# Reordering the evacuations, exponentials and head outputs of a self-attention loop on Trainium2

## What was changed

On ScalarE the head's high part (`head_hi`) moves from the end of a turn of the loop to the start of the turn after it, ahead of the exponentials; the copy of `pt` moves from between the second and third exponential to between the fourth and fifth; the copy of the next item's keys (`kh_out`) moves from the middle of the exponentials to behind the last. On VectorE the low part of the head (`head_lo`) goes from the end of the item to between the fourth and fifth score tile of the next turn, `pt_out` from before the seventh tile to behind the eighth, and `qh_out` behind the first reciprocal. The low parts of nine staged weights go from VectorE to GpSimd, behind their high parts. TensorE's program is the same.

```diff
@@ -316,8 +316,11 @@
                 nc.gpsimd.tensor_tensor(t, t, rinv[:, 0:HB].unsqueeze(2).broadcast_to((P, HB, P)), ALU.mult)\
                     .then_inc(s_even, 1)
                 if PROJ_AT + i < G0:
-                    _, hi, _, cols = staged[PROJ_AT + i]
+                    _, hi, lo, cols = staged[PROJ_AT + i]
                     split_hi(PROJ_AT + i, hi, cols)
+                    pool.wait_ge(w_hi, PROJ_AT + i + 1)
+                    nc.gpsimd.tensor_tensor(lo, ring[:, slot_of(PROJ_AT + i), 0:cols], hi.bitcast(F32), ALU.subtract)\
+                        .then_inc(w_lo, 1)
                 if i >= ITEMS - 2:
 
                     for h in range(2 * (i - ITEMS + 2), 2 * (i - ITEMS + 2) + 2):
@@ -442,23 +445,31 @@
 
             kh_out(0)
             conv_hi(5)
+            def head_hi(i):
+                act.wait_ge(pv_mm, i)
+                p_ = (i - 1) % PAIRS
+                nc.scalar.activation(ot_r[:, (i - 1) % 2, 0, :], PVB[:, :], ACT.Identity,
+                                     bias=bvs[:, p_:p_ + 1]).then_inc(o_hi, 1)
+
             for i in range(ITEMS + 2):
+                if 2 <= i <= ITEMS:
+                    head_hi(i - 1)
                 for e in range(2):
-                    if e == 1 and i + 1 < ITEMS:
-                        kh_out(i + 1)
+                    if e == 1 and 1 <= i < ITEMS:
+                        pt_out(i)
                     if e == 1 and i == ITEMS - 1:
                         values_split(2, 3)
                     if i < ITEMS:
                         for b in range(HB):
                             k = 4 * e + b
-                            if k == 2 and i >= 1:
-                                pt_out(i)
                             act.wait_ge(s_max, 8 * i + k + 1)
                             t = sc[:, i % 2, e, b, :]
                             nc.scalar.activation(t, t, ACT.Exp, scale=-1.0, bias=nmx[:, i % 2, k:k + 1],
                                                  accum_out=sums[:, i % 2, k:k + 1]).then_inc(s_exp, 1)
                     elif i == ITEMS and e == 0:
                         pt_out(i)
+                if i + 1 < ITEMS:
+                    kh_out(i + 1)
                 if i == ITEMS + 1:
                     row_norm(0)
                     row_norm(1)
@@ -470,11 +481,8 @@
                 if i == ITEMS:
                     act.wait_ge(xv_mm, 1)
                     nc.scalar.copy(vals[:, 0, 0, :], J0[:, :]).then_inc(xv_sb, 1)
-                if 1 <= i <= ITEMS:
-                    act.wait_ge(pv_mm, i)
-                    p_ = (i - 1) % PAIRS
-                    nc.scalar.activation(ot_r[:, (i - 1) % 2, 0, :], PVB[:, :], ACT.Identity,
-                                         bias=bvs[:, p_:p_ + 1]).then_inc(o_hi, 1)
+                if i == ITEMS:
+                    head_hi(i)
                 if i % PAIRS == 0 and i < ITEMS:
                     for m in range(0, B, 2):
                         act.wait_ge(va_mm, i + m + 1)
@@ -735,34 +743,41 @@
             dve.wait_ge(mask_ld, 16)
             nc.vector.tensor_reduce(anyv[:], mask_u[:, :, :], AX_X, ALU.max).then_inc(any_rdy, 1)
             dve.wait_ge(any_rdy, 1)
+            def head_lo(i):
+                p_, u = (i - 1) % PAIRS, (i - 1) % 2
+                dve.wait_ge(o_hi, i)
+                nc.vector.scalar_tensor_tensor(ot_r[:, u, 1, :], PVB[:, :], bvs[:, p_:p_ + 1],
+                                               ot_r[:, u, 0, :].bitcast(F32), ALU.add, ALU.subtract)\
+                    .then_inc(o_lo, 1)
+
             for i in range(ITEMS + 2):
                 if i < ITEMS:
 
                     dve.wait_ge(s_mm, i + 1)
                     for k in range(8):
                         e, b = divmod(k, HB)
-                        if k == 6 and i >= 1:
-                            pt_out(i)
+                        if k == HB and i >= 2:
+                            head_lo(i - 1)
                         nc.vector.tensor_tensor_reduce(
                             sc[:, i % 2, e, b, :], S2[e][:, b * P:(b + 1) * P], causal[:], -1.0, BIG,
                             ALU.add, ALU.min, nmx[:, i % 2, k:k + 1]).then_inc(s_max, 1)
                 if i == ITEMS:
+                    head_lo(i - 1)
+                if 1 <= i <= ITEMS:
                     pt_out(i)
-                if i + 1 < ITEMS:
-                    qh_out(i + 1)
                 if i < ITEMS:
                     for e in range(2):
                         k = slice(4 * e, 4 * e + 4)
                         dve.wait_ge(s_exp, 8 * i + 4 * e + 4)
                         nc.vector.reciprocal(rinv[:, k], sums[:, i % 2, k]).then_inc(s_rcp, 1)
+                        if e == 0 and i + 1 < ITEMS:
+                            qh_out(i + 1)
                         if e:
 
                             dve.wait_ge(s_rcp, 2 * i + 2)
                             t = sc[:, i % 2, 1, :, :]
                             nc.vector.tensor_tensor(t, t, rinv[:, k].unsqueeze(2).broadcast_to((P, HB, P)),
                                                     ALU.mult).then_inc(s_odd, 1)
-                        if e == 0 and 1 <= i <= G0 - PROJ_AT:
-                            split_static(PROJ_AT + i - 1, PROJ_AT + i)
                         if e == 0 and ITEMS - HB <= i:
 
                             row = i - ITEMS + HB
@@ -778,12 +793,8 @@
                     nc.vector.scalar_tensor_tensor(yt_r[:, 1, t], Y[:, :], bos[:, 0:1],
                                                    yt_r[:, 0, t].bitcast(F32), ALU.add, ALU.subtract)\
                         .then_inc(y_lo, 1)
-                if 1 <= i <= ITEMS:
-                    p_, u = (i - 1) % PAIRS, (i - 1) % 2
-                    dve.wait_ge(o_hi, i)
-                    nc.vector.scalar_tensor_tensor(ot_r[:, u, 1, :], PVB[:, :], bvs[:, p_:p_ + 1],
-                                                   ot_r[:, u, 0, :].bitcast(F32), ALU.add, ALU.subtract)\
-                        .then_inc(o_lo, 1)
+                if i == ITEMS:
+                    head_lo(i)
                 if i % PAIRS == 0 and i < ITEMS:
                     for m in range(1, B, 2):
                         dve.wait_ge(va_mm, i + m + 1)
```

## What the kernel has to compute

```python
x = lax.conv_general_dilated(inputs, conv_w, ...) + conv_b
q, k, v = jnp.split(x, 3, axis=-1)                 # 8 blocks of 128 tokens, width 128
qh = jnp.einsum('btd,dhe->bthe', q, wq) + bq       # 16 heads of 64
kh = jnp.einsum('btd,dhe->bthe', k, wk) + bk
vh = jnp.einsum('btd,dhe->bthe', v, wv) + bv
scores = jnp.einsum('bqhe,bkhe->bhqk', qh * scale, kh)
scores = jnp.where(causal, scores, NEG_INF)
p = jax.nn.softmax(scores, axis=-1)
o = jnp.einsum('bhqk,bkhe->bqhe', p, vh)
o = jnp.einsum('bqhe,hed->bqd', o, wo) + bo
return o @ proj_w + proj_b
```

## The kernel as it stood

| Quantity | Before |
|---|---|
| median of 3 runs | 1064.66 us |
| profiled execution | 1062.64 us, span 1060.8 us |
| TensorE busy | 1023.6 us (96%) |
| VectorE busy | 812.1 us (77%) |
| ScalarE busy | 378.4 us (36%) |
| GpSimd busy | 147.0 us (14%) |
| one plain item, 96.98 to 103.25 us | 6.27 us: TensorE busy 5.49, VectorE 5.33, ScalarE 4.82, GpSimd 1.95 |
| mean granted TensorE clock | 0.994 |

### Its profile

One profiled execution on the slowest core, in us unless ns is written; L12 is line 12 of the kernel. 1 busy time (PEld: TensorE's weight loads), 2 busy tenths in 40 slices (PEclk: granted clock), 3 DMA queues, 4 the chain that ended last, 5 costly groups with the idle time before them and its releaser, 6 DMA issues.

```text
span 1060.8 us, 16675 instructions
## 1 busy us (share of the span) xinstructions
PE 1023.6 (96%) x5408; PEld 851.8 (80%) x5408; DVE 812.1 (77%) x2779; ACT 378.4 (36%) x1149; POOL 147.0 (14%) x127
## 2 busy tenths in 40 slices
PE   8998998889999999999999999999999999999896
PEld 7876676768888888888888888888888888888684
DVE  7338888887887788778877886887688768885767
ACT  3127777543333333233323333333333233333231
POOL 2602213422001100000000000000101010000000
PEclk9999999999999999999999999999999999999899
DMA  7101101111220112011201110121022102100002
GB/s 254 60 21 40 51 11 42 40 39 54 66 75 17 46 55 60 13 42 55 60 13 42 55 60 13 54 60 48 8 64 62 40 3 64 62 1 1 1 1 79
DMA packets 33028, 48.62 MB, mean 46 GB/s; under 512 B 5057, under 2 KB 12225, under 8 KB 32961
## 3 DMA queue, kind: packets, MB, share of 16 engines
q1 hardware_dynamic: 30096, 46.67, 14.4%
q10 hardware_dynamic: 2864, 1.22, 0.4%
HBM read 45.78 MB, written 2.10 MB: 45 GB/s over the span
## 4 chain that ended last, share of the span: by engine, by line
PE 72%; DVE 15%; ACT 8%; issue 3%; DMA 0%; SPq 0%; DVEq 0%; ACTq 0%
PE bank L979 21%; PE bank L980 20%; PE bank L981 20%; ACT sc L458 5%; PE bank L1201 5%; PE bank L1212 4%; DVE pt L848 4%; DVE sc L762 1%; ACT sc L528 1%; DVE r_q L878 1%; PE bank L987 1%; DVE r_q L784 1%; ACT kt L409 1%; DVE r_q L590 1%; DVE st L613 1%
## 5 line engine op out<-in xcount | busy, mean ns | idle before, releaser
L848 DVE STREAM_TRANSPOSE pt<-sc 32x128 f32<-32x128 f32 x1008 | 305.1, 303 | 15.0
L306 POOL TENSOR_TENSOR bm<-maskb,pb 128x512 f32<-128x512 bf16 x64 | 75.0, 1172 | 721.0 <-DVE nmx L829 696.9
L509 ACT COPY qt<-bank 128x512 f32<-128x512 f32 x64 | 37.6, 588 | 293.4 <-PE bank L981 293.4
L528 ACT ACTIVATE sc<-sc,nmx 128x128 f32<-128x128 f32 x256 | 99.8, 391 | 82.1 <-DVE nmx L829 82.1
L979 PE MATMUL bank<-r_q,r_c 128*128 128x512 f32 x256 | 105.5, 412 | 1.1 <-DVE r_q L590 0.5
L820 DVE TENSOR_TENSOR r_o<-bank,r_o 128x512 fp32r<-128x512 f32 x64 | 44.1, 690 | 80.4 <-ACT r_o L523 68.3
L979 PE MATMUL bank<-r_q,r_o 128*128 128x512 f32 x256 | 101.2, 395 | 4.4 <-DVE r_o L820 4.3
L979 PE MATMUL bank<-r_x,r_a 128*128 128x512 f32 x256 | 100.0, 391 | 1.5 <-ACT vals L435 0.8
L980 PE MATMUL bank<-r_q,r_o 128*128 128x512 f32 x256 | 100.6, 393 | 0.0
L981 PE MATMUL bank<-r_q,r_o 128*128 128x512 f32 x256 | 100.6, 393 | 0.0
L981 PE MATMUL bank<-r_q,r_c 128*128 128x512 f32 x256 | 100.3, 392 | 0.0
(11 more groups left out here) (162 smaller groups left out, 1878.8 us busy)
## 6 DMA issues: line engine op xcount, KB each, us to landing
ring<-in_xv SPq DMA_DIRECT2D x32, 256.0 KB, 2.7
ring<-in_xq SPq DMA_DIRECT2D x32, 256.0 KB, 2.9
ring<-in_xk SPq DMA_DIRECT2D x32, 256.0 KB, 2.7
ring<-in_xo SPq DMA_DIRECT2D x32, 256.0 KB, 2.9
ring<-in_ctx_t SPq DMA_DIRECT2D x8, 256.0 KB, 2.6
pb<-in_pos SPq DMA_DIRECT2D x32, 64.0 KB, 2.4
out_x<-acc SPq DMA_DIRECT2D x8, 256.0 KB, 2.0
vals<-in_conv_w SPq DMA_DIRECT2D x2, 768.0 KB, 8.8
```

What stands on the lines that cost most here:

```text
L306: nc.gpsimd.tensor_tensor(bm[:, q % 2, :, :], maskb[:, HB * n:HB * n + HB, :], pb[:, h, :].unsqueeze(1).broadcast_to((P, HB, P)), ALU.add)\
L509: nc.scalar.copy(qt[:], J0[:, :]).then_inc(xq_sb, 1)
L528: nc.scalar.activation(t, t, ACT.Exp, scale=-1.0, bias=nmx[:, 0, b:b + 1], accum_out=sums[:, 0, b:b + 1]).then_inc(xs_exp, 1)
L848: ins = nc.vector.transpose(pt[j * SQ:(j + 1) * SQ, 0, :].rearrange("p (b q) -> p b q", b=HB)[:, :, i * SQ:(i + 1) * SQ], scb[i * SQ:(i + ...
```

## A guess before measuring

The 16 items were taken as bound by a VectorE-ScalarE loop, 6.27 us per plain item, becoming 5.80. Gains of 3.3, 1.9 and 0.9 less 0.6 made 5.5, say 5 us: 1059.7 us, range 1056.5 to 1063.3.

## Measured

The kernel needs nearly the same time, 0.44% less.

The changed kernel takes 1059.22 us (median of 6 runs, 1058.51 to 1060.73) against 1064.38 us for the kernel before, measured beside it: a ratio of 0.9956 with a 95% interval of 0.9945 to 0.9967, so 3.5 to 5.9 us faster. The profiled spans are 1057.0 and 1060.8 us.

The account below looks back on a forecast made before the run.

Parts of the forecast that it names:

- the forecast's terms: Items 1 to 7 gain 3.3 us, item 8 loses 0.6, items 9 to 11 gain 1.9, items 12 to 14 0.9.
- The main cause: In plain items, a VectorE-ScalarE loop of 6.27 us becomes one through key copy and scores of 5.80 us.
- the trade: In plain items, the next scores can't start before the key copy, which takes 0.67 us.
- The size of the loop: Plain item: 0.32 + 3.57 + 0.67 + 0.1 + 1.14, that is 5.80 us against 6.27, 0.47 less.
- Item 8: Its product with the values starts about 1 us later behind the later pt copy, losing about 0.6 us.
- The later items: Items 9 to 11, with more VectorE work behind the item, give 1.9 us; items 12 to 14 about 0.9.
- GpSimd has room: GpSimd can take nine subtractions from VectorE; no separate gain in us was given.
- The strongest way to be slower: Head's high part waits for its product before the exponentials: items 6.5 us, kernel about 1068 us; slower by over 0.2%: 0.06.

## Review

### Why the prediction held, point by point

The forecast was a gain of about 5 us, to 1059.7 us; measured were 1059.22 us, and 3.5 to 5.9 us by the interval. The mechanism of the plain item was right. That the total came within 0.5 us is partly luck: the forecast's terms added up to 5.5 us, and the same terms measured 4.14 in the traces (2.66 - 0.60 + 1.46 + 0.62), every gain smaller than forecast.

**The main cause.** The forecast said that the old loop of an item, exponentials with the key copy among them and then VectorE's normalising and low part of the head, gives way to a new one: exponentials, key copy, scores, next tile. That is what happened, and it sets the outcome: a plain item fell from 6.27 to 5.88 us, the 5.88 being 0.33 + 3.58 + 0.68 + 0.09 + 1.20 read from the changed timeline. The new loop is shown as the bound by moving the key copy alone back among the exponentials: the item fell further to 5.45 us and the kernel to 1056.01 us (ratio to the kernel before 0.9931; the whole change has 0.9956).

**Each half is enough.** With only the heads' parts deferred an item took 5.72 us and the kernel 1056.52 us; with only the key and query copies made late it took 5.93 us and the kernel 1059.64 us. The kernel before took 1062.98 us beside these. The savings don't add: the late key copy fixes the loop at about 5.9 us whatever is taken off VectorE's tail. The whole change is therefore slower per item than its better half, by 5.88 - 5.72 = 0.16 us in a plain item. The forecast named the trade (the scores become serial behind the key copy) but didn't ask whether the head's deferral alone, whose loop adds up to about 5.6 us (0.32 to the first exponential, 4.14 of ScalarE, 0.23, and 0.88 of normalising), was shorter.

**The size of the loop.** The sum said 5.80 us, a gain of 0.47 per item; it was 0.39. The term that was too small is the one from the start of the scores to the first tile: 1.14 us, taken from the start of item 9 in the kernel before, was 1.20 in a plain item; the other 0.02 are roundings of the other terms. So items 1 to 7 gave 2.66 us and not 3.3. VectorE's normalising, forecast to end some 0.7 us before the scores, took 1.09 us instead of 0.88 and left 0.54 us of waiting: still beside the loop.

**Item 8.** The forecast charged it 0.6 us, since its product with the values would start about 1 us later behind a later pt copy, with the value products behind it. It lost 0.60 (10.48 to 11.08): the size was right, the reason mostly not. The product did start 3.19 us after the first tile (123.64 - 120.45) instead of 2.14 in the same item before (125.65 - 123.51). But 0.85 of these 1.05 us were there before it came to pt: TensorE began the projections that stand ahead of the product 0.74 us after the first tile (121.19), where before it had begun them 0.11 us ahead of the tile (123.40), since the scores now come just before the tile and no longer lie ready. The pt copy ended with the projections, and between them and the product stand 0.12 us of wait. With only the key and query copies late and the pt copies where they were, the product still started 2.92 us after the tile and the item took 10.81. From the product to the next scores TensorE then took 6.68 us where it had taken 7.13 with waits, which gave 0.45 back.

**The later items.** For items 9 to 11 1.9 us was estimated and 1.46 measured; for 12 to 14 0.9 and 0.62. Both were estimates without a chain worked out for each item. Items 12 to 14 now take 5.88 us each, 0.08 more than the forecast's loop, as the plain items do; that is 0.24 of the 0.28 missing. Item 9 takes 5.89 where it took 6.80. Items 10 and 11, which also project results, have another limit: each still takes 7.00 us (7.27 before), and TensorE works through each with one wait of 0.12 us, ahead of the product with the values. In the changed kernel's chain (start us, us, what), from the product with the values through the projection to the next scores:

```profile
140.60 1.09 PE bank L1123 x16
141.70 0.43 PE bank L990
...
143.28 1.09 PE bank L1084 x16
```

That the key copy is not what holds them is shown by the run with it back among the exponentials, where they took 7.01 and 7.00 us.

**Item 15 was left out of the sum.** It lost 0.46 us (6.31 to 6.77, up to the last pt copy), nearly all in one instruction: VectorE's normalising took 1.25 us instead of 0.80 while GpSimd made two low parts of weights beside it. The last pt copy follows the normalising's end by 0.75 us in both kernels. In the timeline before, and then in the changed kernel's:

```profile
178.36 0.80 DVE L762 TENSOR_TENSOR sc<-sc,rinv 128x512 f32<-128x512 f32 x1
```

```profile
173.26 2.95 POOL L330 TENSOR_TENSOR r_q<-ring,r_q 128x512 fp32r<-128x512 f32 x2
...
173.83 1.25 DVE L779 TENSOR_TENSOR sc<-sc,rinv 128x512 f32<-128x512 f32 x1
```

That the overlap lengthens it is read from the traces; no run took GpSimd's work away there.

**GpSimd has room.** This held: with the nine subtractions GpSimd was busy 21.40 of the 41.22 us of items 1 to 7, and the tile waited for the scores and not for it. But the move gained nothing that can be measured here: with the nine subtractions put back on VectorE an item took 5.89 us and the kernel 1058.73 us, the same ratio of 0.9956. Only item 9 noticed, 6.18 us against 5.89.

**The strongest way to be slower** was that the head's high part would wait for its product ahead of the exponentials and add its 0.67 us to the loop. It didn't: the product ended at 101.20, the high part started at 101.41 directly behind the key copy and took 0.68, and ScalarE still idled 1.06 us ahead of the next exponential.

**What stays open.** By medians the whole change is 5.2 us faster, by the traces 3.8; the interval of 3.5 to 5.9 holds both, and nothing here separates them. The profiled execution of the kernel before took 1062.64 us, 1.7 less than the median beside the changed kernel, and its median beside the four experiments was 1062.98; so the gain may be nearer the traces' figure. The later pt copies were never tried by themselves. The two best variants differ in their details (item 8 takes 10.67 us with the heads alone and 11.10 with the pt copies late as well), and were not joined. What is left to gain in a plain item is little as long as TensorE's program stays: of the 5.88 us of the changed kernel its own work is 5.35 (5.88 - 0.13 - 0.40), and the best variant's item takes 5.45.

### What to carry to other kernels

When work is moved out of a loop between two engines, write down every loop through the same work as a sum of durations, the new one too: here the key copy left the exponentials (0.57 us) and became the head of a chain through TensorE of 0.68 + 0.09 + 1.20 us. If two moves each take a piece out of the same loop, work out each alone, since one may make the bound that hides the other. Here the instruction whose result another engine needs next, the key copy, was better early, even inside a busy stretch (5.45 us an item against 5.88); the head's parts, whose result TensorE needs only in the next item, could go where their engines had time.

### What the runs showed of the hardware

In these traces, how long VectorE and GpSimd took for work in SBUF hung on which of them started first. VectorE's normalising (128x512 f32) took 0.69 us when it started 0.03 us ahead of GpSimd's subtraction, which then took 1.80 us (a subtraction of this size that started first took 1.27 in item 15 of the kernel before); the normalising took 0.88 in a plain item before, where GpSimd's cast had started 0.27 us earlier, 1.09 in the changed kernel, where the cast had started 0.07 us earlier, and 1.25 in item 15, 0.57 us into two subtractions. The cast took 0.60 to 0.61 us when it came first and 1.07 when it started 0.39 us into the normalising (the kernel with the heads alone). VectorE's subtraction of weights took 0.66 us in a plain item before and 1.12 when it started 0.47 us into GpSimd's multiplication (100.82 against 100.35, the kernel with the subtractions put back). Each time the one that came later paid.

The Trainium skill, page "SBUF — State Buffer", section "Who interferes with whom", says that a VectorE instruction with two SBUF inputs contends with a GpSimd instruction that reads SBUF, and in its summary that the second to issue fully blocks until the first ends. That the later one pays, these traces agree with; a wait for the whole rest they don't quite show: 0.54 us of cast were left in the changed kernel's item, and the normalising became 0.40 us longer (durations on GpSimd are rough in this profile). In the changed kernel's plain items the price falls beside the loop; in item 15 it cost most of 0.46 us, and with the heads' parts deferred alone it lay in the loop (0.98 us instead of 0.69).
